# Moving value units, row maxima and transposes to other steps of a fused double-attention and MoE kernel

## The diff under test

The step of each value unit was worked out by a rule (two or three steps behind its last score); it now comes from a table, the same for all iterations. The jobs stood at place 0 of steps given by several short tables; they now stand at place 0 or 1 of steps given by one table a kind, where a negative step lies in the iteration before, and one above 51 in the iteration behind. The first iteration keeps the places of its maxima, and the first ten maxima of the second iteration keep theirs or a later one. The two jobs "rope" of a following iteration move from steps 3 and 4 of one iteration to steps 27 and 35 of the one before it. One wait, ahead of the first transposes behind the loop, is added for the sum whose job is the last but one.

```diff
-def unit_steps(iters):
-    at = []
-    for n in range(iters * UNITS_AN_ITERATION):
-        it, u = divmod(n, UNITS_AN_ITERATION)
-        last = it * STEPS + LAST_STEP[u]
-        step = last + (3 if on_diagonal(u) else 2)
-        if n:
-            step = max(step, at[-1] + (3 if UNITS[u][2] == 0 else 1))
-        at.append(step)
...
-UNIT_STEP = unit_steps(ITERS)
+UNIT_STEPS = (6, 8, 9, 11, 14, 16, 17, 19, 21, 23, 24, 26, 28, 30, 32, 34, 36, 39, 41, 42, 44, 46, 47, 49, 51, 53, 55, 55)
+UNIT_STEP = [it * STEPS + step for it in range(ITERS) for step in UNIT_STEPS]
...
-EARLY_STEPS = (30, 32, 34, 36, 38, 40, 42, 44, 47, 49)
-MAX_STEPS = (8, 10, 12, 14, 16, 18, 20, 22)
+MAX_PLACES = ((-30, 1), (-27, 0), (-23, 0), (-21, 0), (-19, 0), (-15, 1), (-12, 0), (-9, 1), (-4, 1), (-2, 1), (0, 0), (2, 0), (5, 0), (7, 0), (8, 1), (10, 0), (12, 0), (15, 1))
+OUT_PLACES = ((27, 1), (38, 0), (56, 1), (65, 0))
+NEG_MAX_PLACE = (20, 1)
+ROPE_PLACES, COS_PLACES = ((-25, 1), (-17, 0)), ((1, 0), (20, 1))
 FIRST_MAX_STEPS = (6, 7, 8, 10, 11, 13, 14, 16, 17, 18, 19, 20, 21, 22, 23, 25, 26, 27)
+FIRST_NEG_MAX_PLACE, FIRST_ROPE_PLACES, FIRST_COS_PLACES = (29, 0), ((12, 0), (15, 0)), ((30, 0), (31, 1))
...
+def max_place(it, n):
+    if it == 0:
+        return FIRST_MAX_STEPS[n], 0
+    if it == 1 and n < EARLY:
+        return EARLY_STEPS[n] - STEPS, 0
+    step, place = MAX_PLACES[n]
+    return (max(step, n - EARLY), place) if it == 1 else (step, place)
...
             pe.wait_ge(probs_ready, ITERS * STEPS)
             transpose_f(0)
+            pe.wait_ge(aux_read, fills_through("out", ITERS - 1, 2))
             pe.wait_ge(sums_copied, 4 * ITERS)
             transpose_attention(2)
```

More of the change, by code:

```diff
@@ L113 @@
 MAX_JOBS = [(pair, fill) for fill in range(len(MAX_FILLS)) for pair in range(2)]
-EARLY = 10
 FIRST_JOBS = [("rope", 0, 0), ("rope", 0, 1)]
-EARLY_STEPS = (30, 32, 34, 36, 38, 40, 42, 44, 47, 49)
-MAX_STEPS = (8, 10, 12, 14, 16, 18, 20, 22)
+MAX_PLACES = ((-30, 1), (-27, 0), (-23, 0), (-21, 0), (-19, 0), (-15, 1), (-12, 0), (-9, 1), (-4, 1), (-2, 1), (0, 0), (2, 0), (5, 0), (7, 0), (8, 1), (10, 0), (12, 0), (15, 1))
+OUT_PLACES = ((27, 1), (38, 0), (56, 1), (65, 0))
+NEG_MAX_PLACE = (20, 1)
+ROPE_PLACES, COS_PLACES = ((-25, 1), (-17, 0)), ((1, 0), (20, 1))
@@ L121 @@
 FIRST_MAX_STEPS = (6, 7, 8, 10, 11, 13, 14, 16, 17, 18, 19, 20, 21, 22, 23, 25, 26, 27)
-def jobs_of(it):
[L127 to L132, removed]
-    else:
[L134 to L144, removed]
@@ L147 @@
[L147 to L150, removed]
+FIRST_NEG_MAX_PLACE, FIRST_ROPE_PLACES, FIRST_COS_PLACES = (29, 0), ((12, 0), (15, 0)), ((30, 0), (31, 1))
+EARLY, EARLY_STEPS = 10, (30, 32, 34, 36, 38, 40, 42, 44, 47, 49)
+def max_place(it, n):
[5 more added lines that the diff above has]
+    return (max(step, n - EARLY), place) if it == 1 else (step, place)
@@ new lines, in jobs_of @@
+def jobs_of(it):
+    base = it * STEPS
+    out = [(base + step, place, ("out", it, n)) for n, (step, place) in enumerate(OUT_PLACES)]
+    if it == ITERS - 1:
+        out[2] = (base + 46, 0, ("out", it, 2))
+    out += [(base + step, place, ("max", it, n)) for n in range(len(MAX_JOBS)) for step, place in (max_place(it, n),)]
+    step, place = NEG_MAX_PLACE if it else FIRST_NEG_MAX_PLACE
+    out += [(base + step, place, ("neg_max", it, 0))]
+    if it < ITERS - 1:
+        for kind, places in (("rope", ROPE_PLACES if it else FIRST_ROPE_PLACES), ("cos", COS_PLACES if it else FIRST_COS_PLACES)):
+            out += [(base + step, place, (kind, it + 1, n)) for n, (step, place) in enumerate(places)]
+    else:
+        out += [(base + 3, 0, ("att", it, 0)), (base + 4, 0, ("att", it, 1)), (base + 28, 0, ("wo", it, 0)), (base + 32, 0, ("wo", it, 1))]
+    return out
@@ L151 @@
+JOBS = [(min(step, END), place if step < END else 0, job) for it in range(ITERS) for step, place, job in jobs_of(it)]
+JOBS = [(-1, 0, job) for job in FIRST_JOBS] + sorted(JOBS, key=lambda x: (x[0], x[1], x[2][0] == "max", x[2]))
 JOBS_AT = {}
```

## The computation

```python
xn = _layernorm(x)
# branch 1: cosine attention, no mask
q, k = _l2norm(xn @ Wq.T), _l2norm(xn @ Wk.T)          # per head, 8 columns
o1 = softmax(g_scale * q @ k.T) @ (xn @ Wv.T)
# branch 2: causal attention with rotary embedding, then the experts
y = _rmsnorm(xn, g1)
scores = where(causal, rope(y @ wq) @ rope(y @ wk).T / sqrt(8), -inf)
h = xn + (softmax(scores) @ (y @ wv)) @ wo
z = _rmsnorm(h, g2)
o2 = h + sum_e comb[:, e] * ((silu(z @ w1[e]) * (z @ w3[e])) @ w2[e])   # comb: top 2 of 4
out = x + o1 + o2
```

## Where the time went without the edit

| | |
|---|---|
| time, median of 3 runs | 671.62 us (668.32 to 673.11) |
| span of the profiled execution | 666.6 us |
| TensorE matmul (PE) busy | 623.5 us, 94% |
| ScalarE (ACT) busy | 463.4 us, 70% |
| VectorE (DVE) busy | 378.0 us, 57% |
| mean granted TensorE clock | 0.994 of full speed |

### Its profile

The page is one execution under the profiler, slowest core; times in us unless marked ns, Lnnn a source line. Parts: engine busy times, 40 slices in busy tenths (PEclk is TensorE's granted clock), DMA queues, the critical chain, the costliest instruction groups (busy, mean ns, idle before and its releaser), DMA issues.

```text
span 666.6 us, 11655 instructions
## 1 busy us (share of the span) xinstructions
PE 623.5 (94%) x4222; PEld 289.1 (43%) x4222; DVE 378.0 (57%) x1094; ACT 463.4 (70%) x531; POOL 105.9 (16%) x257
## 2 busy tenths in 40 slices
PE   6879889999999999999999999999999899999996
PEld 5655333333333333333333333343333456565564
DVE  6798876476455636646564673655552366533433
ACT  1458767888898788889878888988988634422221
POOL 4486002102100310210021021022001310000000
PEclk8989999999999999999999999999999999999999
DMA  3003214113031220407223040221000000000000
GB/s 89 1 0 49 33 19 64 24 27 55 12 49 22 45 39 11 65 4 188 34 35 49 3 64 13 37 44 24 1 3 1 1 0 1 17 0 17 2 16 16
DMA packets 17527, 19.52 MB, mean 29 GB/s; under 512 B 6720, under 2 KB 14144, under 8 KB 17472
## 3 DMA queue, kind: packets, MB, share of 16 engines
q1 hardware_dynamic: 15072, 18.50, 15.6%
q10 hardware_dynamic: 2400, 0.30, 0.3%
HBM read 3.84 MB, written 1.05 MB: 7 GB/s over the span
## 4 chain that ended last, share of the span: by engine, by line
PE 75%; ACT 12%; DVE 8%; issue 3%; DMA 1%; SPq 0%; POOL 0%; ACTq 0%; DVEq 0%; POOLq 0%
PE ps L1354 26%; PE ps L1335 20%; ACT probs L726 10%; PE ps L1440 7%; PE ps L1425 5%; PE ps L1426 5%; PE ps L1265 4%; PE ps L1302 3%; PE ps L1288 1%; PE ps L1284 1%; DVE probs L1201 1%; DVE xn L825 1%; DVE masked_scores L887 1%; PE ps L1236 1%; DMA x_tok<-in_x 1%
## 5 line engine op out<-in xcount | busy, mean ns | idle before, releaser
L726 ACT ACTIVATE probs<-ps 128x1024 f32<-128x1024 f32 (+2 forms) x416 | 391.9, 991 | 74.0 <-PE ps L1335 71.9
L887 DVE CUSTOM_DVE_ANT_0 masked_scores<-ps,mask_q 128x384 bf16<-128x384 f32 (+3 forms) x256 | 111.7, 488 | 66.9 <-PE ps L1265 65.6
L1354 PE MATMUL ps<-probs,v_cos_pad 128*32 128x512 f32 x1024 | 136.4, 605 | 0.0
L1335 PE MATMUL ps<-q_cos_t,k_cos_t 64*128 64x512 f32 x512 | 122.7, 477 | 4.7 <-ACT probs L726 4.4
L601 POOL TENSOR_SCALAR_AFFINE_SELECT probs<-probs 128x512 f32<-128x512 f32 x64 | 40.4, 637 | 402.2 <-ACT probs L726 402.2
L1335 PEld LDWEIGHTS ps<-q_cos_t,k_cos_t 64*128 64x128 f32 x512 | 47.8, 183 | 122.8 <-ACT probs L726 84.0
L891 DVE TENSOR_REDUCE neg_piece<-ps 128x1 f32<-128x512 f32 x128 | 82.4, 686 | 31.6 <-PE ps L1265 31.0
L1335 PE MATMUL ps<-q_causal_t,k_causal_t 64*128 64x512 f32 (+3 forms) x384 | 72.5, 415 | 13.5 <-ACT probs L726 12.8
L775 ACT ACTIVATE probs<-ps 128x512 f32<-128x512 f32 x48 | 28.5, 596 | 79.3 <-PE ps L1426 71.7
L1354 PE MATMUL ps<-probs,v_causal_pad 128*32 128x512 f32 (+3 forms) x768 | 78.5, 496 | 0.3 <-POOL probs L601 0.3
L1335 PEld LDWEIGHTS ps<-q_causal_t,k_causal_t 64*128 64x128 f32 x384 | 32.9, 183 | 91.2 <-ACT probs L726 66.2
(11 more groups left out here) (153 smaller groups left out, 459.9 us busy)
## 6 DMA issues: line engine op xcount, KB each, us to landing
q_causal_t<-parts_t_rope SPq DMA_DIRECT2D x64, 64.0 KB
q_cos_t<-parts_t_cos SPq DMA_DIRECT2D x56, 64.0 KB
k_cos_t<-parts_t_cos SPq DMA_DIRECT2D x28, 64.0 KB
k_cos_t<-parts_t_cos SPq DMA_DIRECT2D x56, 32.0 KB
parts_cos<-in_w SPq DMA_DIRECT2D x2, 768.0 KB, 5.5
x_tok<-in_x SPq DMA_DIRECT2D x4, 256.0 KB, 4.4
k_causal_t<-parts_t_rope SPq DMA_DIRECT2D x16, 64.0 KB
k_causal_t<-parts_t_rope SPq DMA_DIRECT2D x32, 32.0 KB
```

The source lines that it names most:

```text
L726: act.activation(step_probs(n), step_scores(n), ACT.Exp).then_inc(probs_ready, 1)
L887: ins = dve.tensor_tensor_reduce(out=masked_scores[:, head % 2, at:at + keys], in0=scores, in1=mask_q[:, BANK - keys:BANK], scale=-1.0, sc ...
L1335: ins = pe.matmul(slot(n)[:, i, at:at + width], rounded(keys[:, j * P:(j + 1) * P]), rounded(queries[:, q0:q0 + width]), start=True, stop= ...
L1354: ins = pe.matmul(acc[32 * h:32 * h + 32, lo:], v, unit_probs(n)[:, h, lo:], start=j == 0, stop=True, skip_group_check=True)
```

## A guess before measuring

TensorE was taken to bound the loop, with a floor near 54.9 us an iteration. Winning 1.6 us in each of seven steady iterations gives 11 us less, so 660.5 us, between 653 and 670.

## Timing with the edit

Change in run time: -2.8%.

The changed kernel takes 650.33 us (650.25 to 651.76, 4 runs) beside 669.97 us (666.82 to 673.11) for the kernel before on the same chip: ratio 0.9724, 95% interval 0.968 to 0.9768.

The account below looks back on a forecast made before the run.

Parts of the forecast that it names:

- TensorE bounds the loop: Steady iteration: TensorE busy 54.89 of 57.00 us, ScalarE 48.99 us, VectorE 32.34 us, so TensorE sets the pace.
- waits for ScalarE's exponential two steps back: Scores have two slots; printed waits at steps 20, 36 and 42 are 0.53, 0.50 and 0.35 us.
- the gain lies where two neighbouring steps hold too little other work for TensorE: Four places where two neighbouring steps hold together only one row maximum, about 0.5 us each, make the 2.1 us.
- TensorE's printed idle time would fall from 2.1 to about 0.5 us an iteration: After the change only steps 41 to 43 stay light, a quarter unit between two maxima, leaving about 0.5 us.
- an iteration cannot fall below TensorE's printed busy time of 54.9 us: TensorE keeps every instruction, so an iteration's floor stays near 54.9 us and only 2.1 us can be won.
- the term for an iteration: Time a steady iteration was to gain from fewer TensorE waits: 1.6 us.
- seven iterations gain alike: Seven steady iterations of the loop gain 1.6 us each, 11 us in all; the last iteration gains little.
- the first keeps its places: The first iteration's places were taken as unchanged by the new order.
- The start of the sum: Whole time of the kernel before, 671.62 us, from which the 11 us were taken to reach 660.5 us.
- The way to the other side: Three sums' next units wait some 0.5 us each for VectorE's copy: about 682 us; slower by over 1%, chance 0.09.

## Looking back

### Why the prediction was right in kind and too small

The forecast was 660.5 us (653 to 670), 11 us less than before; measured were 650.33 us, a ratio of 0.9724. Point by point:

- That TensorE bounds the loop, that a score (the matmuls of a step) waits for ScalarE's exponential two steps back, since there are two slots, and that the gain lies where two neighbouring steps hold too little other work for TensorE: right, and the main cause of the outcome. The old order has four such light pairs (steps 18 and 19, 34 and 35, 41 and 42, 48 and 49). Waits for ScalarE cost 4.3 us of each 57.1 us iteration before the change (up to 0.3 us of that may be VectorE's) and 1.7 us of 54.5 us after it. Shown by both orders with ScalarE's exponential taken over half of the columns only: the changed order then runs in 52.8 us with 0.03 us of idle time, and the old order in 54.8 us, with its remaining waits at the same four light pairs. Four transposes moved into those pairs alone gave 1.4 us of the 2.6 us, while two of them moved out of the crowded steps into places that were not light gave nothing (57.3 us).
- That TensorE's printed idle time would fall from 2.1 to about 0.5 us an iteration: right to the tenth (2.11 to 0.45 us).
- That an iteration cannot fall below TensorE's printed busy time of 54.9 us, since its instructions stay the same, so that only 2.1 us can be won: this step failed, and with it the size. The same instructions were printed as busy for 55.0 us in the old order, 54.05 us in the new one and 52.77 us in the new one with the exponential cut to half. One score of the old order, behind a maximum and a step without other work, shows 0.54 us of idle time, but the starts around that wait are 1.04 us apart where 0.32 us is the distance without a wait: it costs about 0.7 us, because the matmul ahead of the wait is printed with its full 0.50 us, of which a follower would hide a part. So the term for an iteration should have been 2.6 us and not 1.6 us, which makes the loop 16.6 us shorter and not 11 us.
- That seven iterations gain alike, and the first keeps its places: nearly. Six gain 2.6 us each, the first and the last 1.0 us together. The first did not keep all its places: its row maxima stand where they stood, but its value units follow the new table.
- The start of the sum, 671.62 us, was the median of three runs, and a part of the miss is the luck of that draw. The kernel before takes 666.4 to 666.9 us in runs with a mean granted clock of 0.996 or 0.997, which three of the four runs of the changed kernel had (0.995 the fourth). From 671.62 us the loop's 16.6 us lead to 655.0 us, inside the range; the last 4.7 us go with the clock. Nothing shows that the new order raised it: the changed kernel with half of the exponential ran at 0.989.
- The way to the other side, value units that wait for VectorE's copy of the sum since they stand one step closer to it: it did not happen in the changed kernel, where no value unit of the loop shows such a wait. It is not imaginary: with the new steps of the value units and the old jobs, one unit of the iteration read waited 0.31 us for that copy.

The parts of the change cannot be added. The value units alone gave 0.2 us an iteration, the jobs alone (row maxima, transposes, sums) lost 1.5 us, and both together gained 2.6 us, since a light place is made by two neighbours.

The Trainium skill, page "Perfetto Trace Analysis", section "Identifying the Most-Contended Engine", says that TensorE's busy share is not a good measure of how close a kernel is to its roofline, because pipelined instructions look smaller in the trace. The trace agrees that the share misleads, but here in the other direction: 54.05 of 54.50 us were printed as busy, and 1.7 us could still be had, as the matmuls ahead of waits are printed longer than they hold TensorE when followed at once. The same page of the Trainium skill, section "Per-engine timelines", says that a matmul's printed end is estimated, not observed; the runs here show only that 421 matmuls had 54.05 and 52.77 us of busy time with nothing changed on TensorE but its waits.

What stays open: the other 1.2 us of the 2.6 us lie in the moves that were not taken one by one. With half of the exponential both orders come to the same 52.8 us apart from waits, so these are waits as well; which move closes which one was not tried.

### What to carry to other kernels

Where an engine that works in order is held by a round trip to another (score, exponential, next score), sum the work of each two neighbouring steps and fill the pairs that fall short of the trip; here four jobs moved gave half of the gain, and thinning a crowded step gave none. Cost a wait by the distance of the starts around it against the same pattern without a wait, not by the printed idle time: here about 0.7 us against 0.54 us, and 4.3 against 2.1 us an iteration. Treat a table of places as one thing: half of it can be worse than none. And take the start of a sum from runs at the same granted clock: here nearly 5 us lay between the two.

### What was not expected of the hardware

A score of two matmuls with 512 columns holds TensorE for 0.42 us between value units, 0.32 us behind a maximum and about 0.24 us next to another score, while the first two are printed with 0.49 and 0.39 us, and a pair of scores with 0.73 us. So the same 421 matmuls have no single busy time: 52.77 us without waits in the new order and 55.0 us with them in the old. And halving the columns of the exponential, which took ScalarE's busy time from 48.97 to 28.57 us an iteration, did not end TensorE's waits for it in the old order: four of 0.18 to 0.24 us were left.
